# A scan's state in PSUM, scan and ranking operations in turn, and a fourth slot for gathered rows

### What is the reference?

```python
# recurrence: 64 states x 64 features, 1152 positions
lam = exp(einsum('bld,nd->blnd', sigmoid(u @ W_lam.T + b_lam), -8 * softplus(A)))
bu  = einsum('bln,bld->blnd', b, u) * sqrt(1 - lam**2 + 1e-6)
h   = scan(h = lam * h + bu)                 # along the positions
y   = einsum('bln,blnd->bld', c, h)
...
# product keys, per token and head (8 heads): 2 x 64 similarities
scores, idx = top_k(sim, 16)                 # both sides
score = scores[0][:, None] + scores[1][None] # 256 sums, index idx0 + 64 * idx1
final, pk = top_k(score, 16); w = softmax(final)
k = sum_j w[j] * keys_table[ind[j]]          # 16 rows of 4096 per head
v = sum_j w[j] * values_table[ind[j]]
out = causal_attention(q, k, v) @ Wo
```

### Which lines change?

The state of a unit is no longer in SBUF rings (`v_r`, `hs_r`): the product, the scaling and the scan work in place in a PSUM bank. The first 128 units alternate between two banks (the third bank of `wide`, and `acc`); later units all use the third bank of `wide`. Where `wide`'s third bank or `acc` has another user, waits order the two. The freed part of the arena takes `b_ring`, and `rows` has four slots. The lag falls from 5 ticks to 3, the loads of `b` and `c` are issued together, and VectorE's functions are generators: within a period one operation group of the scan and one of the ranking are issued in turn, and the wait for a ranking operation's own end stands after the yield. In a period the dense tick now comes ahead of the scan.

```diff
-LAG = 5
+LAG = 3
+EARLY_UNITS = 4 * PAIRS
-SLOTS = 3
+SLOTS = 4
+        state_late = wide[:, 2, 0:CH]
+        state_early = (state_late, acc[:, 0:CH])
-        arena = sb("arena", [P, 13 * CH])
+        arena = sb("arena", [P, 12 * CH])
-        lam_r, v_r, z_r, hs_r, cy_r = ring(0, 3), ring(3, 3), ring(6, 2), ring(8, 2), ring(10, CY_SLOTS)
-        b_ring = sb("b_ring", [P, 2, 2, CH])
+        lam_r, z_r, cy_r = ring(0, 3), ring(3, 2), ring(5, CY_SLOTS)
+        b_ring = arena[:, 8 * CH:].rearrange("p (a b c) -> p a b c", a=2, b=2)
...
+            def state_of(u):
+                return state_early[u % 2] if u < EARLY_UNITS else state_late
+            def state_in(u):
+                n, slots = u // PAIRS, 2 if u < EARLY_UNITS else 1
+                b = u // UNITS
+                if u % UNITS == 0 and b > 1:
+                    dve.wait_ge(wide_use.drained, wide_use.after(("turned", TILES * (b - 1) - 1, HEADS - 1)))
+                dve.wait_ge(b_in[u // 2 % 2], 16 * (u // 4 + 1))
+                ring_free(dve, cy_ready, u - slots + 1)
+                nc.vector.tensor_tensor(state_of(u), b_ring[:, u // 2 % 2, u % 2, :], u_t[:, n % 2, :],
+                                        ALU.mult).then_inc(bu_ready, 1)
+            def state_scaled(u):
+                dve.wait_ge(bu_ready, u + 1)
+                dve.wait_ge(z_ready, u + 1)
+                nc.vector.tensor_tensor(state_of(u), z_r[u % 2], state_of(u), ALU.mult).then_inc(scaled, 1)
+            def state_scan(u):
...
+                nc.vector.tensor_tensor_scan(state_of(u), lam_r[u % 3], state_of(u), start,
+                                             ALU.mult, ALU.add).then_inc(scanned, 1)
+            def state_out(u):
+                p = u % PAIRS
+                dve.wait_ge(scanned, u + 1)
+                nc.vector.tensor_copy(carry[:, p:p + 1], state_of(u)[:, CH - 1:CH]).then_inc(carried, 1)
+                dve.wait_ge(c_in[u // 2 % 2], 16 * (u // 4 + 1))
+                ring_free(dve, y_summed, u - CY_SLOTS + 1)
+                nc.vector.tensor_tensor(cy_r[u % CY_SLOTS], state_of(u), c_ring[:, u // 2 % 2, u % 2, :], ALU.mult
+                                        ).then_inc(cy_ready, 1)
             def scan_tick(j):
...
+                new, old = unit_at(j, 1), unit_at(j, 2)
+                new_early = new is not None and new < EARLY_UNITS
+                old_early = old is not None and old < EARLY_UNITS
+                if new_early:
+                    state_in(new)
+                    yield
+                if old_early:
+                    state_scan(old)
+                    yield
+                if new_early:
+                    state_scaled(new)
+                    yield
+                if old_early:
+                    state_out(old)
+                    yield
+                if new is not None and not new_early:
+                    state_in(new)
+                    yield
+                    state_scaled(new)
+                    yield
+                    state_scan(new)
+                    yield
+                    state_out(new)
+                    yield
...
             def after(ins):
                 ranked[0] += 1
+                mine = ranked[0]
                 ins.then_inc(rank_step, 1)
-                dve.wait_ge(rank_step, ranked[0])
+                yield
+                dve.wait_ge(rank_step, mine)
                 plain(dve)
...
+            def in_turn(*parts):
+                parts = list(parts)
+                while parts:
+                    parts = [part for part in parts if next(part, done) is not done]
...
                 for i, (ticks, dense, pieces, chores) in enumerate(periods):
-                    scan_ticks(ticks)
                     for _, x in dense[:1]:
                         dense_tick(x)
+                    in_turn(scan_ticks(ticks), rank(pieces))
                     gap(i)
-                    rank(pieces)
...
+                    if done == 0:
+                        pe.wait_ge(cy_ready, EARLY_UNITS)
...
             def scores(g, h):
                 hp, half = h // 2, DIM * (h % 2)
+                if g % TILES == TILES - 1:
+                    pe.wait_ge(cy_ready, UNITS * min(g // TILES + 2, BATCH))
                 free_wide(("score", g, h))
```

More of the change, by code:

```diff
@@ L613, in spread_rows @@
                                .broadcast_to([2 * COPIES, DIM // COPIES, 2 * CH])).then_inc(landed[pair % 2], 16)
-            kept, b_next, c_next, part_next = [0], [0], [0], [0]
+            kept, next_pair, part_next = [0], [0], [0]
             pairs = ALL_CHUNKS * PAIRS // 2
             def scan_tick(j):
-                while b_next[0] < pairs and SCAN_AT[2 * b_next[0]] <= j + 2 and 2 * b_next[0] // PAIRS < kept[0]:
-                    pair = b_next[0]
+                while next_pair[0] < pairs and SCAN_AT[2 * next_pair[0]] <= j + 2 and 2 * next_pair[0] // PAIRS < kept[0]:
+                    pair = next_pair[0]
                     sync.wait_ge(bc_stored, 4 * 16 * (2 * pair // PAIRS + 1))
@@ L624, in scan_tick @@
                     spread_rows(b_ring, b_in, 0, pair)
-                    b_next[0] += 1
-                while c_next[0] < pairs and SCAN_AT[2 * c_next[0]] + 1 <= j:
-                    pair = c_next[0]
                     ring_free(sync, cy_ready, 2 * pair - 2)
                     spread_rows(c_ring, c_in, 1, pair)
-                    c_next[0] += 1
+                    next_pair[0] += 1
             def dense_tick(x):
@@ L1037, in front @@
                     plain(dve)
-            def scan_tick(j):
[L1041 to L1073, removed]
@@ new lines, in state_scaled @@
+            def state_scaled(u):
[3 more added lines that the diff above has]
+            def state_scan(u):
+                n, p = divmod(u, PAIRS)
+                dve.wait_ge(scaled, u + 1)
+                dve.wait_ge(lam_ready, u + 1)
+                start = 0.0
+                if n % CHUNKS:
+                    start = carry[:, p:p + 1]
+                    dve.wait_ge(carried, u - PAIRS + 1)
+                nc.vector.tensor_tensor_scan(state_of(u), lam_r[u % 3], state_of(u), start,
+                                             ALU.mult, ALU.add).then_inc(scanned, 1)
@@ L1096, in scan_ticks @@
                     if what == "s":
-                        scan_tick(a)
+                        yield from scan_tick(a)
                     else:
                         gate_rows(a)
+                    yield
             def out_of_scan(n, part):
@@ L1136, in max_a @@
                     last = nc.vector.max(top_v[:, q, 0:8], sims[:, q, :])
-                after(last)
+                yield from after(last)
             def find_a(g, k):
@@ L1141, in find_a @@
                     by_side = [P, 2, len(DENSE_HEADS), KEYS]
-                    after(nc.vector.tensor_tensor(
+                    yield from after(nc.vector.tensor_tensor(
                         apart[:].rearrange("p d s k -> p s d k"),
@@ L1182, in pair_values @@
             def pair_values(g, k):
-                after(nc.vector.scalar_tensor_tensor(
+                yield from after(nc.vector.scalar_tensor_tensor(
                     idx1[:], top_i[:, HEADS:, :], float(KEYS),
                     head_base[:].unsqueeze(2).broadcast_to([P, HEADS, TOP]), ALU.mult, ALU.add))
-                after(pairs(cand[:], top_v[:, 0:HEADS, :], top_v[:, HEADS:, :]))
+                yield from after(pairs(cand[:], top_v[:, 0:HEADS, :], top_v[:, HEADS:, :]))
             def pair_rows(g, k):
-                after(pairs(cand_i, top_i[:, 0:HEADS, :], idx1[:]))
-                after(nc.vector.tensor_copy(
+                yield from after(pairs(cand_i, top_i[:, 0:HEADS, :], idx1[:]))
+                yield from after(nc.vector.tensor_copy(
                     cand_of[:], hot_f[:, 0:HEADS * CANDS].unsqueeze(2).broadcast_to([P, HEADS * CANDS, 2])))
@@ L1213, in shift @@
                         last = nc.vector.match_replace(cand[:, h, :], best[:, h, 8:16], cand[:, h, :], LOWEST)
-                after(last)
+                yield from after(last)
                 nc.vector.tensor_copy(best_of[:], best_at[:])
                 ring_free(dve, weight_ready, g)
-                after(nc.vector.tensor_copy(zmax[:], best[:, :, 0]))
+                yield from after(nc.vector.tensor_copy(zmax[:], best[:, :, 0]))
                 nc.vector.tensor_tensor(best[:], best[:], zmax[:].unsqueeze(2).broadcast_to([P, HEADS, TOP]),
@@ L1242, in add_up @@
                 for n, far in ((25, 25), (12, 12), (6, 6), (3, 3), (1, 1), (1, 2)):
-                    after(nc.vector.tensor_tensor(table[:, :, 0:n, :], table[:, :, 0:n, :],
+                    yield from after(nc.vector.tensor_tensor(table[:, :, 0:n, :], table[:, :, 0:n, :],
                                                   table[:, :, far:far + n, :], ALU.add))
@@ L1253, in counts @@
                 d = len(DENSE_HEADS)
```

(28 more changed lines are left out.)

### Where does the old version spend its time?

One profiled execution on the slowest core, in us unless ns is written; L12 is line 12 of the kernel. 1 busy time (PEld: TensorE's weight loads), 2 busy tenths in 40 slices (PEclk: granted clock), 3 DMA queues, 4 the chain that ended last, 5 costly groups with the idle time before them and its releaser, 6 DMA issues.

```text
span 5378.4 us, 65538 instructions
## 1 busy us (share of the span) xinstructions
PE 3517.8 (65%) x15800; PEld 2195.5 (41%) x15800; DVE 3580.8 (67%) x12857; ACT 2956.7 (55%) x7782; POOL 3849.6 (72%) x3654
## 2 busy tenths in 40 slices
PE   4234455557768857677778857677778746567656
PEld 2122233334445434444445534344445534344445
DVE  5687768887887687767777687767877755412211
ACT  4357545665564465575574565575575534434443
POOL 0377777777766677777777677777777777777774
PEclk6555565568868868868878868868878968878766
DMA  5244334342332343242242343242242212212111
GB/s 124 69 118 126 97 93 113 101 117 76 94 92 77 97 116 89 85 125 73 86 115 77 95 119 90 85 120 80 82 118 68 65 55 67 62 57 67 58 52 30
DMA packets 219534, 474.57 MB, mean 88 GB/s; under 512 B 76996, under 2 KB 89988, under 8 KB 218116
## 3 DMA queue, kind: packets, MB, share of 16 engines
q0 software_dynamic: 116736, 239.31, 15.8%
q1 hardware_dynamic: 102422, 231.08, 15.8%
HBM read 450.06 MB, written 20.05 MB: 87 GB/s over the span
## 4 chain that ended last, share of the span: by engine, by line
DVE 30%; POOL 23%; PE 17%; issue 15%; ACT 13%; DMA 2%; DVEq 1%; SPq 1%; POOLq 0%; ACTq 0%
POOL rows L692 23%; ACT rows L843 7%; DVE arena L1072 4%; PE small L1594 4%; DVE arena L1061 2%; DVE arena L1055 2%; PE acc L1492 2%; DVE hot_f L1243 2%; PE s_bank L1504 2%; DVE e_ring L1082 2%; PE wide L1562 2%; DVE rows L1325 1%; PE wide L1429 1%; PE wide L1571 1%; DVE arena L1046 1%
## 5 line engine op out<-in xcount | busy, mean ns | idle before, releaser
L692 POOL DMA_INDIRECT rows<-in_tables,row_i x3648 | 3849.2, 1055 | 1470.4 <-issue 1468.3
L843 ACT ACTIVATE rows<-rows,weight 128x128 f32<-128x128 f32 x3648 | 1088.5, 389 | 307.3 <-DMA rows<-in_tables,row_i 307.0
L1504 PE MATMUL s_bank<-turned_parts,select 128*128 128x384 bf16 x1920 | 487.8, 369 | 303.9 <-ACT e_ring L787 302.9
L1594 PE MATMUL small<-rows,ident 128*128 128x128 f32 x3648 | 645.6, 351 | 45.7 <-DVE rows L1325 45.2
L1594 PEld LDWEIGHTS small<-rows,ident 128*128 128x128 f32 x3648 | 629.8, 267 | 74.5 <-issue 73.3
L1492 PE MATMUL acc<-e_ring,t_ring 128*128 128x384 f32 x1280 | 614.0, 565 | 9.7 <-issue 8.5
L1325 DVE TENSOR_TENSOR rows<-rows 128x1024 f32<-128x1024 f32 x228 | 277.8, 1218 | 488.8 <-ACT rows L843 488.5
L1571 PE MATMUL wide<-ident,prob 128*128 128x128 f32 x1440 | 280.9, 340 | 487.3 <-ACT prob L829 486.7
L1562 PE MATMUL wide<-k_t,q_t 64*128 64x512 f32 (+3 forms) x960 | 465.3, 604 | 105.1 <-issue 99.7
L1082 DVE SCALAR_TENSOR_TENSOR e_ring<-m_bank,e_ring 128x384 f32<-128x384 f32 x640 | 351.5, 549 | 229.5 <-PE m_bank L1515 97.1
L1515 PE MATMUL m_bank<-turned_parts,select 128*128 128x384 bf16 x640 | 233.2, 364 | 398.4 <-DVE e_ring L1082 397.1
(11 more groups left out here) (180 smaller groups left out, 5517.6 us busy)
## 6 DMA issues: line engine op xcount, KB each, us to landing
b_ring<-bc_rows SPq DMA_DIRECT2D x192, 384.0 KB
c_ring<-bc_rows SPq DMA_DIRECT2D x192, 384.0 KB
rows<-in_tables,row_i POOLq DMA_INDIRECT x3648
t_ring<-in_dense_tables SPq DMA_DIRECT2D x160, 256.0 KB
bc_rows<-bc_f SPq DMA_DIRECT2D x48, 384.0 KB
arena<-in_x SPq DMA_DIRECT2D x11, 1024.0 KB, 11.7
arena<-in_x SPq DMA_DIRECT2D x3, 896.0 KB
out<-out_s SPq DMA_DIRECT2D x36, 32.0 KB
```

The costliest lines, as they stand in the source:

```text
L692: nc.gpsimd.indirect_dma_start(rows[:, i % SLOTS, j, :], None, tables, bass.IndirectOffsetOnAxis(ap=row_i[:, g % AHEAD, at:at + 1], axis=0 ...
L843: last = nc.scalar.mul(rows[:, at, j, :], rows[:, at, j, :], weight[:, g % AHEAD, h, j:j + 1])
L1504: mm = nc.tensor.matmul(s_bank[:, 0:CH], select[:, c, :], turned_parts[:, n % 2, d, i, :], start=(i == 0), stop=(i == 2))
L1594: mm = nc.tensor.matmul(small[:, 0:ROW], ident[:], rows[:, slot(g, h), j, :], start=(j == 0), stop=(j == FOLDED - 1))
```

### What were the times without the change?

| | |
|---|---|
| median of 3 runs | 5380.38 us (5379.39 to 5384.63) |
| the profiled execution's own time | 5380.23 us, span 5378.4 us |
| TensorE matmul busy | 65% |
| VectorE busy | 67% |
| ScalarE busy | 55% |
| GpSimd busy | 72%, 3654 instructions |
| mean granted TensorE clock | 0.749 |

### What did the forecast say?

GpSimd's gathers were taken to nearly set the pace mid-kernel and alone to set it at the end. 85 us of slot waits plus 5 us at the start gave 5380 - 90 = 5290 us, range 5220 to 5370.

### What happened to the run time?

New time over old: 0.9664, so faster.

The kernel after takes 5200.95 us (5197.67 to 5203.70, four runs) against 5381.10 us (5379.39 to 5384.63), a ratio of 0.9664 with a 95% interval of 0.9647 to 0.9681.

What follows compares the result with a forecast made beforehand.

Steps and rivals of the forecast that it cites:

- the start: At the kernel's start, a lag shorter by two ticks starts the first ranking a few microseconds earlier: 5 us gained.
- an aside: If gathers also run faster beside a VectorE that touches SBUF less, the time goes to 5220 us.
- the slot: Mid-kernel, not the tail: a fourth slot removes about two thirds of 130 us of GpSimd waits, 85 us.
- The rival: Later units: single-bank drains, 0.5 us on each of 256, plus a ScalarE wait cancelling gathers' gain: 5510 us; slower 0.11.

### Why was the prediction wrong: the gathers themselves became shorter?

The forecast was 5290 us, 90 us less; the kernel took 5200.95 us, 180 us less.

**The main cause.** GpSimd issues 3648 gathers one behind the other; their records, its idle time and some 59 us more are the whole time. With the scan's state in PSUM the gathers' records fell from 3849 to 3741 us, because three of the four operations of a scan unit no longer read two SBUF operands. With the state of 320 of 384 units put back into SBUF and all else as in the change, records were 3858 us and the kernel took 5290.06 us, 89 us more; with three slots the same step cost 83 us (5246.72 to 5329.44 us). That is about half of the 180 us. The fourth slot is worth 46 us, and 48 us are gained by the rest of the change together.

**The step that failed.** The prediction's sum had 85 us from the fourth slot, 5 us from the start, and nothing for the gathers' records: it took 3849 us of records as fixed. Shorter records stood beside the sum as an aside, without a working, that would bring another 70 us and set the range's end at 5220 us. In fact records fell by 108 us, and the state in PSUM alone is worth 89 us, while the slot gave 46 us. The profile before had a bound on the term: the mean record was 1055 ns where an undisturbed one took 944 ns, 3648 x 0.111 = 405 us of lengthening, three times the waits. The same trace could have said how much of it the change could reach: gathers that began inside the scan's products or the scan were 147 us too long in all; with the state in PSUM 16 us are left, on the one product that still reads two SBUF operands.

The Trainium skill has this as a rule, in "SBUF — State Buffer", section "Who interferes with whom": a VectorE instruction with two SBUF inputs contends with a GpSimd instruction that reads SBUF, and one with at most one SBUF input outside the 2-port modes does not. By that rule, the traces agree: of 512 gathers that began inside the scan's operations with two SBUF operands 443 were long, and of 451 that began inside those with one operand in a bank none was. A gather held up in this way ended 0.75 to 0.82 us after the end of the VectorE operation. What inside the chip holds it these runs do not show.

**Right: the slot.** The prediction counted 130 us of waits for a free slot and hoped for 85 us of them. GpSimd's idle time fell by 69 us. Three slots instead of four, all else as in the change, cost 46 us (5246.72 us), and 39 us with the state in SBUF (5329.44 against 5290.06 us), without touching the records (3744 us). The mechanism was right and its size about half of what was counted on; the rest of the fall in idle time belongs to other parts of the change.

**Mis-sized: the start.** Five microseconds were expected of an earlier first gather; it came 1.1 us earlier (213.6 to 212.5 us).

**The rival was half right.** The prediction feared that one state bank would let VectorE drain between dependent operations, and priced it at 0.5 us a unit. The drains are real: dependent products start 0.59 us apart, independent ones 0.47 us. With scan and ranking issued in sequence instead of in turn the kernel took 5293.53 us, 93 us more than with the change, while its records were as short (3722 us); VectorE was busy 77 us longer and GpSimd waited 113 us longer. In the change the alternation fills these drains, so that this rival did not come. That the longer waits come from slots that stay full for longer is argued, not measured.

**What the alternation is worth depends on where the state is.** Built alone into the kernel before it made it 39 us slower (5419.61 against 5380.83 us): VectorE's busy time fell by 41 us, but the gathers' records rose by 61 us. The rise stands on gathers that began inside operations with two SBUF operands: 24 us more inside the scan's, 31 us inside the ranking's 16-bit ones, 9 us inside the halving of the gathered rows. With the state in PSUM the same alternation is worth 93 us. It may not be added to the other parts as a term of its own.

**What stays open.** With state in SBUF and three slots, what is left of the change still gains 48 us (5329.44 against 5377.46 us); GpSimd's idle time is 50 us shorter and the records are as before. That kernel has the alternation, the dense tick ahead of the scan, the shorter lag, the joint loads, one state tile in place of five, and 64 units whose state stayed in a bank. The alternation with the dense tick moved cost 39 us in the kernel before; what it costs or gives here, and which of the others makes up the gain, was not tried.

### What carries over to other kernels?

Before costing a change, compare the mean of the bounding engine's records with their median: here the difference was mostly contention, and it was worth more than the waits that the idle column shows. Then see inside which operations of the other engine the long records began, and count those that the change touches. Where GpSimd issues gathers back to back, moving one operand of VectorE's operations into PSUM cost VectorE nothing here (553 against 549 ns) and freed the gathers that begin inside these operations. Alternating independent operations on an engine paid where those in a row depended on each other; where the engine disturbs another that sets the end, it made the kernel slower.

### What did the runs show of the hardware that was not expected?

- A scan in place in a PSUM bank takes as long as from SBUF to SBUF: 1016 ns after, 1008 ns before, for 384 columns with a carry.
- VectorE's products of 384 columns have records of about 0.55 us, but independent ones start 0.47 us apart and dependent ones 0.59 us: a wait on the operation just before costs 0.12 us. The Trainium skill, in "VectorE: DVE Perf Modes", section "The DRAIN you can't avoid", reports eight copies that took the same time with and without a semaphore after each; for the products here the measurement says otherwise. The same section also says that a next operation which is not held starts earlier, and with that the 0.47 us agree.
- A gather costs GpSimd 0.94 us of record and 0.30 us between records, undisturbed. One that begins inside a VectorE operation with two SBUF operands ends 0.81 or 0.82 us after the end of a product, 0.75 us after the end of a scan. With the state in PSUM 297 us of lengthening are left, 123 us of them inside the halving and 142 us inside the ranking's 16-bit operations.
